# Three stages of one kernel on new schedules

## The diff under test

In the transformer each engine's order in a period is new. TensorE turns the result of the tile two back, instead of one back; it turns q and k of the next tile right after the weights, with the value projection and the gated network's matmuls in between; the mean and the variance stand near the end of the period, and the gated network runs one period later. VectorE, ScalarE and GpSimd follow with the same steps in an order that fits it; GpSimd's layer norm now comes first in a period. The ternary network is written anew: one period for a sequence, with hidden matmuls of sequence t, mean of t-1, output and variance of t-2 on TensorE; x is split in a high and a low part for two single-pass matmuls with the exact ternary weights; the sums of four tiles are halved on GpSimd and VectorE ahead of the mean and variance matmuls; the layer norm's weight is folded into the projection, its bias into one column; the inverse deviation is a logarithm, an exponential and a correction step, and it scales the output of the projection instead of the hidden values. Retention is the same in both.

The diff, cut to its core (TensorE's and GpSimd's order in the transformer; of the ternary network only new lines):

```diff
 
         def half(t):
 
-            return (t - 1) // 2 if is_tile(t - 1) and t % 2 == 0 else None
+            return (t - 2) // 2 if is_tile(t - 2) and t % 2 == 1 else None
 
         def layer_of(n):
             return n // (SEQS * TPS)
 
         turns, use = [], {}
         for t in range(FIRST_PERIOD, PERIODS):
-            if job(t, 4) is not None:
-                turns.append(("out", job(t, 4)))
-            if job(t, 2) is not None:
-                turns.append(("var", job(t, 2)))
             if is_tile(t):
                 turns.append(("max", t))
-            if job(t, 1) is not None:
-                turns.append(("mean", job(t, 1)))
+            if is_tile(t - 2):
+                turns += [("on", t - 2, 0), ("on", t - 2, 1)]
+            if job(t, 5) is not None:
+                turns.append(("out", job(t, 5)))
             if is_tile(t):
                 turns += [("pt", t, 0), ("pt", t, 1)]
+            if is_tile(t + 1):
+                turns += [("qk", t + 1, 0), ("qk", t + 1, 1)]
+            if job(t, 4) is not None:
+                turns += [("gate", job(t, 4), 0), ("val", job(t, 4), 0)]
+            if is_tile(t + 1):
+                turns += [("qk", t + 1, 2), ("qk", t + 1, 3)]
+            if job(t, 4) is not None:
+                turns += [("gate", job(t, 4), 1), ("val", job(t, 4), 1), ("gate", job(t, 4), 2), ("val", job(t, 4), 2)]
+            if job(t, 2) is not None:
+                turns.append(("mean", job(t, 2)))
             if job(t, 3) is not None:
-                turns += [("gate", job(t, 3), 0), ("val", job(t, 3), 0)]
-            if is_tile(t - 1):
-                turns += [("on", t - 1, 0), ("on", t - 1, 1)]
-            if job(t, 3) is not None:
-                turns += [("gate", job(t, 3), 1), ("val", job(t, 3), 1), ("gate", job(t, 3), 2), ("val", job(t, 3), 2)]
-            if is_tile(t + 1):
-                turns += [("qk", t + 1, i) for i in range(4)]
+                turns.append(("var", job(t, 3)))
             if half(t) is not None:
                 turns.append(("wo", half(t)))
         for n, turn in enumerate(turns):
...
                 nc.gpsimd.memset(v2[:, :, 0, :], 0.0)
                 nc.gpsimd.memset(kt[:, :, 0:WIN], 0.0).then_inc(zeroed, 1)
                 for t in range(FIRST_PERIOD, PERIODS):
+                    if job(t, 4) is not None:
+                        layer_norm(job(t, 4))
                     if is_tile(t + 1):
                         refine(t + 1)
                         scale(t + 1, 0)
                         add(t + 2, 0)
                         add(t + 2, 1)
                         bound(t + 2)
-                    if job(t, 2) is not None:
-                        layer_norm(job(t, 2))
                     if (t + 4) % TPS == 0 and (t + 4) // TPS < NJ:
                         low_x((t + 4) // TPS)
                     l, rest = divmod(t + 3, SEQS * TPS)
...
                 for t in range(FIRST_PERIOD, PERIODS):
                     if is_tile(t):
                         score(t)
-                    if job(t, 4) is not None:
-                        mlp_output(job(t, 4))
                     if is_tile(t + 2):
                         project(t + 2, 0)
                         project(t + 2, 1)
-                    if job(t, 2) is not None:
-                        variance(job(t, 2))
                     if is_tile(t):
                         turn_max(t)
-                    if is_tile(t - 1):
-                        weigh(t - 1)
+                    if is_tile(t - 2):
+                        turn_result(t - 2, 0)
+                        turn_result(t - 2, 1)
                     if is_tile(t):
                         shift(t)
                     if is_tile(t + 2):
                         project(t + 2, 2)
                         project(t + 2, 3)
-                    if job(t, 1) is not None:
-                        mean(job(t, 1))
+                    if job(t, 5) is not None:
+                        mlp_output(job(t, 5))
+                    if is_tile(t - 1):
+                        weigh(t - 1)
                     if is_tile(t):
                         weights_across(t, 0)
                         weights_across(t, 1)
-                    if job(t, 3) is not None:
-                        hidden(job(t, 3), 0)
-                    if is_tile(t - 1):
-                        turn_result(t - 1, 0)
-                        turn_result(t - 1, 1)
-                    if job(t, 3) is not None:
-                        hidden(job(t, 3), 1)
+                    if is_tile(t + 1):
+                        turn_qk(t + 1, 0)
+                        turn_qk(t + 1, 1)
+                    if job(t, 4) is not None:
+                        hidden(job(t, 4), 0)
                     if is_tile(t + 1):
                         project_v(t + 1, 0)
+                        turn_qk(t + 1, 2)
+                        turn_qk(t + 1, 3)
+                    if job(t, 4) is not None:
+                        hidden(job(t, 4), 1)
+                    if is_tile(t + 1):
                         project_v(t + 1, 1)
+                    if job(t, 4) is not None:
+                        hidden(job(t, 4), 2)
+                    if job(t, 2) is not None:
+                        mean(job(t, 2))
                     if job(t, 3) is not None:
-                        hidden(job(t, 3), 2)
-                    if is_tile(t + 1):
-                        for i in range(4):
-                            turn_qk(t + 1, i)
+                        variance(job(t, 3))
                     if half(t) is not None:
                         output(half(t))
 
...
+            @block.gpsimd
+            def _(pool):
+                def low(i):
+                    pool.wait_ge(hi_ready, i + 1)
+                    if i >= 2:
+                        pool.wait_ge(fc_done, MT * (i - 1))
+                    nc.gpsimd.tensor_tensor(xlo[:, i % 2, :], xn(i), xhi[:, i % 2, :].bitcast(FP32),
+                                            ALU.subtract).then_inc(lo_ready, 1)
+
+                def sum_hidden(i):
+                    pool.wait_ge(gelu_done, MT * (i + 1))
+                    if i >= 2:
+                        pool.wait_ge(mean_done, i - 1)
+                    nc.gpsimd.tensor_tensor(gs[:, i % 2, :, :], g[:, i % 3, 0:2, :], g[:, i % 3, 2:4, :],
+                                            ALU.add).then_inc(gsum_done, 1)
+
+                def refine(i):
+
+                    x = cor[:, i % 2, :]
+                    pool.wait_ge(cor_ready, i + 1)
+                    nc.gpsimd.tensor_tensor(x, x, rst[:, :], ALU.mult).then_inc(newton, 1)
+                    pool.wait_ge(newton, 3 * i + 1)
+                    nc.gpsimd.tensor_scalar(x, x, -0.5, 1.5, ALU.mult, ALU.add).then_inc(newton, 1)
+                    pool.wait_ge(newton, 3 * i + 2)
+                    nc.gpsimd.tensor_tensor(x, x, rst[:, :], ALU.mult).then_inc(newton, 1)
+
+                low(0)
+                for t in range(PERIODS):
+                    if is_seq(t + 1):
+                        low(t + 1)
+                    if is_seq(t):
+                        sum_hidden(t)
+                    if is_seq(t - 2):
+                        refine(t - 2)
+                def hidden(i):
+                    pe.wait_ge(lo_ready, i + 1)
+                    for j in range(MT):
+                        if i:
+                            pe.wait_ge(gelu_done, MT * (i - 1) + j + 1)
+                        wj = wt[:, j * 128:(j + 1) * 128]
+                        nc.tensor.matmul(bank(j), wj, xhi[:, i % 2, :], start=True, stop=False)
+                        nc.tensor.matmul(bank(j), wj, xlo[:, i % 2, :], start=False, stop=True).then_inc(fc_done, 1)
+
+                def mean(i):
+                    pe.wait_ge(gsum_done, i + 1)
+                    if i:
+                        pe.wait_ge(centered, MT * i)
+                    for k in range(2):
+                        last = nc.tensor.matmul(bank(4), ones4[:, :], gs[:, i % 2, k, :], start=(k == 0), stop=(k == 1))
+                    last.then_inc(mean_done, 1)
+
+                def variance(i):
+                    pe.wait_ge(ssum_done, i + 1)
+                    if i:
+                        pe.wait_ge(cor_ready, i)
+                    for k in range(2):
+                        last = nc.tensor.matmul(bank(5), ones4[:, :], ss[:, k, :], start=(k == 0), stop=(k == 1))
+                    last.then_inc(var_done, 1)
+
+                def output(i):
+                    pe.wait_ge(centered, MT * (i + 1))
+                    if i >= 2:
+                        pe.wait_ge(scaled_out, i - 1)
+                    for j in range(MT):
+                        last = nc.tensor.matmul(bank(6 + i % 2), wp[:, j, :], g[:, i % 3, j, :],
+                                                start=(j == 0), stop=(j == MT - 1))
+                    last.then_inc(proj_done, 1)
+
```

(222 more changed lines are left out.)

41 lines of the change are left out of this document (10 added, 31 removed).

## The program it belongs to

```python
xn = layernorm(x)                                   # x: 8 sequences x 512 tokens x 128
x = x + retention(xn) + transformer(xn)             # retention: 16 heads of 8, a decayed state per token
xn = layernorm(x)
x = x + softmax_attention(xn) + ternary(xn)

def transformer(x):                                 # six layers, 16 heads of 64, window of 32
    for i in range(6):
        s = shift_tokens(x)
        q, k, v = split(s @ Wqkv[i])                # 128 -> 3 x 1024
        q, k = rotary(l2norm(q) * q_scale), rotary(l2norm(k) * k_scale)
        x = softmax_window(q, k, v) @ Wo[i] + x
        n = layernorm(shift_tokens(x)) * g + b
        a, gate = split(n @ W1[i] + b1[i])          # 128 -> 2 x 341
        x = (a * gelu(gate)) @ W2[i] + b2[i] + x

def ternary(x):                                     # weights cut to -1, 0, 1
    h = gelu(x @ cut(W_fc).T)                       # 128 -> 512
    return (layernorm(h) * ln_w + ln_b) @ cut(W_proj).T
```

## Where the time went without the edit

| what | before |
|---|---|
| time of the kernel, median of 3 | 5069.25 us |
| the profiled execution's own time, and its span | 5103.3 us, 5101.5 us |
| busy over the span: TensorE, VectorE, ScalarE, GpSimd | 82%, 59%, 53%, 45% |
| the transformer, scores of one tile to those of four tiles on (2005.8 to 2083.28 us) | 77.5 us |
| starts of successive 128x512 single-pass matmuls in it (L1319) | 0.235 us apart |
| one 128x512 matmul of full fp32 in it (L1438, two instructions) | 1.02 us |
| longest single wait of VectorE's first subtraction in the ternary network (L1919) | 45.1 us |

### Profiler output for the unedited kernel

One profiled execution on the slowest core, in us unless ns is written; L12 is line 12 of the kernel. 1 busy time (PEld: TensorE's weight loads), 2 busy tenths in 40 slices (PEclk: granted clock), 3 DMA queues, 4 the chain that ended last, 5 costly groups with the idle time before them and its releaser, 6 DMA issues. The chain is left out here.

```text
span 5101.5 us, 160385 instructions
## 1 busy us (share of the span) xinstructions
PE 4206.7 (82%) x69250; PEld 2795.4 (55%) x69442; DVE 2997.8 (59%) x4429; ACT 2678.9 (53%) x4886; POOL 2320.4 (45%) x2090
## 2 busy tenths in 40 slices
PE   4868888888888888888888888888888884688866
PEld 2646666666666666666666666666666661222222
DVE  4446565666566666666656665666566554577624
ACT  4235555555555555555555555556555552466643
POOL 0245555555555555555555555555555541111000
PEclk6779999999999999999999999999999996699878
DMA  0022222222222222222222232222222221211000
GB/s 21 3 76 78 57 60 59 61 73 57 62 61 60 75 63 56 67 60 74 56 64 57 56 88 52 61 56 62 65 58 58 59 58 34 31 30 26 14 9 12
DMA packets 161947, 271.56 MB, mean 53 GB/s; under 512 B 40004, under 2 KB 49220, under 8 KB 159972
## 3 DMA queue, kind: packets, MB, share of 16 engines
q1 hardware_dynamic: 161256, 261.39, 20.3%
HBM read 23.96 MB, written 4.19 MB: 6 GB/s over the span
## 5 line engine op out<-in xcount | busy, mean ns | idle before, releaser
L1262 POOL TENSOR_TENSOR tr_qm<-tr_qm,tr_qn 128x1024 f32<-128x1024 f32 x384 | 912.7, 2377 | 816.1 <-DVE tr_qn L1536 816.1
L1651 ACT ACTIVATE tr_sqr<-ps 128x512 f32<-128x512 f32 x768 | 457.8, 596 | 1017.7 <-PE ps L1319 985.8
L1256 POOL TENSOR_TENSOR tr_qm<-tr_qm,tr_rn 128x1024 f32<-128x1024 f32 x384 | 722.7, 1903 | 15.0
L1553 DVE TENSOR_REDUCE tr_nmx<-ps 128x8 f32<-128x512 f32 x384 | 247.5, 686 | 699.8 <-PE ps L1361 678.1
L1533 DVE TENSOR_TENSOR tr_qm<-ps,tr_rope 128x512 f32<-128x512 f32 x768 | 527.3, 687 | 187.7 <-ACT tr_sqr L1651 180.2
L1319 PE MATMUL ps<-tr_whi,tr_xhi 128*128 128x512 f32 x1152 | 557.0, 484 | 48.1 <-POOL tr_wlo L1277 28.0
L1536 DVE TENSOR_TENSOR tr_qn<-ps,tr_rope 128x512 f32<-128x512 f32 x768 | 522.9, 681 | 0.0
L1421 PE MATMUL ps<-ident,tr_qm 128*128 128x128 f32 x3072 | 433.0, 281 | 71.3 <-ACT tr_kt L1695 58.4
L1319 PE MATMUL ps<-tr_wlo,tr_xhi 128*128 128x512 f32 x1152 | 470.4, 408 | 0.4 <-issue 0.3
L1319 PE MATMUL ps<-tr_whi,tr_xlo 128*128 128x512 f32 x1152 | 469.3, 407 | 0.0
L1544 DVE TENSOR_REDUCE tr_ss<-tr_sqr 128x16 f32<-128x1024 f32 x384 | 452.4, 1210 | 0.0
(11 more groups left out here) (216 smaller groups left out, 7411.0 us busy)
## 6 DMA issues: line engine op xcount, KB each, us to landing
tr_v<-tr_tv SPq DMA_DIRECT2D x1152, 128.0 KB
tr_v<-tr_tv SPq DMA_DIRECT2D x672, 64.0 KB
tr_wraw<-in_tr_wqkv SPq DMA_DIRECT2D x6, 1536.0 KB, 6.6
tr_xs<-xa SPq DMA_DIRECT2D x48, 128.0 KB, 2.6
tr_xf<-xa SPq DMA_DIRECT2D x48, 128.0 KB, 2.6
tr_xs<-xa SPq DMA_DIRECT2D x48, 127.8 KB, 3.6
tr_xf<-xa SPq DMA_DIRECT2D x48, 127.8 KB, 3.6
sm_qs<-sm_hi SPq DMA_DIRECT2D x64, 64.0 KB
```

What stands on the lines that cost most here:

```text
L1256: nc.gpsimd.tensor_tensor(x, x, rn[:, n % 2, i, :].unsqueeze(2).broadcast_to([128, HEADS, DH]), ALU.mult).then_inc(scaled, 1)
L1262: nc.gpsimd.tensor_tensor(x, x, qn[:, 2 * i:2 * i + 2, :], ALU.add).then_inc(add_done, 1)
L1651: nc.scalar.activation(sqr[:, i, :], PK[i % 2], ACT.Square).then_inc(sq_done, 1)
```

## On the chip

New time over old: 0.9037, so faster.

The kernel takes 4592.07 us (median of four runs, 4570.16 to 4602.76) against 5078.56 us before, a ratio of 0.9037 with a 95% interval from 0.8991 to 0.9084. The forecast was 4750 us, with 4620 us as its lower end: the direction was right, and the gain of 486.5 us between the medians was half as large again as forecast. The table compares the two profiled executions; the one of the kernel before was 24.7 us longer than its median, so the difference there is 508.6 us.

A forecast was written before the change was run, and what follows sets the result against it. The prediction took TensorE to bound the transformer and latency the ternary network. Its terms summed as 5069 - 215 (transformer) - 105 (ternary network), about 4750 us, between 4620 and 4880.

The forecast's parts named there:

- the waits for copies and for the mean: Transformer, TensorE: the new order removes the wait for the centred x and most of the query-copy wait; key-copy wait stays.
- 4.5 us for each of 48 sequences: Transformer: TensorE's reduced waits save 4.5 us per sequence, 48 times, about 215 us.
- The rival that did not come: Transformer: earlier q/k turns wait for GpSimd's scaling, 2 us in 192 periods, 384 us; about 5390 us; chance of slower 0.04.
- 105 us less: Ternary network: latency-bound 216 us becomes a pipeline of 11 us periods of TensorE work, about 110 us, saving 105 us.

## Looking back

### Why the forecast was right on the direction and too small

**Main cause.** In the transformer the new order takes away TensorE's waits: it idles 175.2 us there in place of 486.8, and the stage goes from 3864.4 to 3468.3 us. With the new order alone, and the old ternary network, the kernel took 4711.54 us, a ratio of 0.9252 (0.9224 to 0.9279) to before. The other 125.2 us are the ternary network's, of which 100.8 are its pipeline: with the pipeline undone and the new operations kept, that stage took 205.5 us, against 104.7 with it and 229.9 before.

**Right: the waits for copies and for the mean.** The forecast took the new order to remove the waits for the query copy and the centred x. The first fell from 96.4 us to 0.7, the second from 75.7 us to nothing. Undoing the parts one at a time brings them back: with q and k turned at the end of the period again, the transformer took 248.5 us more, and TensorE waited 50.7 us for the query copy before the scores; with the mean ahead of the turned weights again, 107.0 us more, and the wait for the centred x was back with 55.9 us. Both runs cost more than these waits: the late q and k also made the gated network wait 66.1 us for its normalized input. The forecast of 4.5 us for each of 48 sequences, 215 us, is near what the waits with a named engine lost, 239.1 us (311.6 of idle time less 72.5 of issue); it was estimated as a whole and not wait by wait, so the closeness is in part luck.

**Wrong: that term left out what the profile calls issue.** The step that failed is "4.5 us less per sequence, 48 times: about 215 us" as the whole of the transformer's gain; the stage gained 396.1 us. TensorE's waits for nothing that the profile shows fell from 127.1 to 54.6 us, 72.5 us that stood in no term. They sit in and behind the blocks of 128 small matmuls, each with its weight load. Before, two projections and one turn lay between the scores' block and the values' block; after, four projections, the turned results and the shift. With the values' matmuls put back after the turned maximum and nothing else changed, these waits rose to 177.3 us and the transformer took 226.4 us more. With only that move made in the kernel before, they fell to 60.5 us.

What TensorE waits for there is most likely its instructions. The profile's row of the instruction queue has 551 packets and 9.03 MB before, 16.4 KB each, which is one for each 257 of the 141,692 instructions that the trace has of TensorE. Of the issue waits of 0.8 us or more in the transformer, 49 of 58 before, all 36 after, and 75 of 79 with the values' matmuls put back ended 1.2 to 1.6 us behind the end of such a transfer; of moments picked at random about one in twenty would, with a transfer every 7 to 8 us. That is a coincidence in time, close as it is, and not a test: no run changed the instructions' size or their supply. The Trainium skill, in Runtime: NRT & Kernel Launch, section Instruction fetch mechanics, says that the instruction memory is refilled in blocks of 16 KiB, 256 instructions; by that, 128 matmuls and 128 weight loads would be one block, an estimate from that section's figure. The packet size agrees. The same section of the Trainium skill calls the cost of crossing such a boundary mostly hidden; that agrees too, as the transformer before has 493 transfers and 58 issue waits of 0.8 us or more, but these 58 took 101.5 us.

**Wrong: busy time was taken as fixed.** The forecast had no term for it. TensorE's busy time in the transformer fell by 84.5 us with the same matmuls. The granted clock of the stage and the busy time go together in these runs; the time at 1.2 GHz, half of full speed, is from the clock's own record in each trace:

| transformer of | idle, us | granted clock | at 1.2 GHz, us | busy, us |
|---|---|---|---|---|
| the kernel after | 175.2 | 1.00 | 10.2 | 3293.1 |
| new order, old ternary network | 192.3 | 1.00 | 10.2 | 3282.0 |
| the mean early again | 262.6 | 0.99 | 58.0 | 3312.7 |
| q and k turned late again | 371.6 | 0.99 | 109.2 | 3345.2 |
| the kernel before | 486.8 | 0.98 | 143.3 | 3377.6 |
| the values' matmuls early again | 306.4 | 0.97 | 232.1 | 3388.3 |
| the kernel before, values' matmuls late | 501.0 | 0.97 | 245.8 | 3397.2 |

The clock accounts for most of the 84.5 us and not for all: 133.1 us less at half speed can give back at most 66.6 us, and the source of the other 18 us or more is open. The clock does not follow the total of the idle time: with the values' matmuls early, TensorE idles less than in the kernel before, and has the lower clock. One timeline of that run shows what comes ahead of a drop: after an issue wait of 2.00 us TensorE goes on at full rate for about 2 us, then the granted clock is 0.60 on average for 4.3 us and a matmul of 0.39 us takes 0.63, and then the clock is 1.00 again. The clock's own record in the trace of before has 40 such drops from 2.4 to 1.2 GHz in the transformer, and in 31 of them the longest wait shortly ahead was an issue wait, in 8 the wait for the centred x; after, there are 3 drops. Not every long wait has a drop behind it: before, 36 of the 91 waits of 1 us or more had one within 10 us, after 3 of 32. That the waits make the clock fall is read from this order in time; no run changed the clock alone. The Trainium skill, TensorE: Matmul & The Clock Gate, section What's actually happening, says that "the default state is throttled, and activity releases the throttle"; the drops after waits agree.

**The parts do not add up.** Undone one at a time, the three parts cost 248.5, 107.0 and 226.4 us, 581.9 in all, more than the 396.1 that they bring together; and the move of the values' matmuls made alone in the kernel before gave no gain: the transformer was 33.7 us longer, in one run. There the turned results, now ahead of the shift, met the PSUM bank of the variance and waited 101.0 us for its correction. In the new order as a whole, mean and variance stand last in their periods, and the turned results wait 17.4 us in all, for the copy of the maximum.

**The rival that did not come.** The slower outcome needed the earlier q and k turns to wait for GpSimd's scaling. From the first scores to the last, the list of TensorE's waits after has no step of GpSimd.

**The ternary network.** The forecast had 105 us less, from a period of 11 us bound by TensorE. It is 125.2 us, with a period of about 9.2 us in which TensorE is busy for 7.9 to 9.2, and ScalarE and GpSimd for about 8; that TensorE bounds it is not shown. The term was right in kind and a little small: it started from 216 us where the stage took 229.9, and ended at 110 where it took 104.7.

The shortfall of the forecast, 320 us against 508.6 between the two profiles, is thus 84.5 of busy time, of which the clock can be at most 66.6, 72.5 of issue, 24.1 of named waits and 20.2 of the ternary network, less 12.7 that the other stages took more. Ahead of the transformer 1.6 were gained; 5.3 were lost at the end of the transformer behind the last scores, which has one period more in the new order, and 9.1 in the softmax attention, whose code is unchanged: 564.2 us before, 573.3 after, 566.4 with the new order alone; its cause is open.

### What to carry to other kernels

When TensorE bounds a stage, add up all its waits, the ones named issue too, and allow for more behind the long ones, since the clock can fall after them. Blocks of many small matmuls did better here apart, with large ones between them; and an order in which every small result goes through few banks must be judged as a whole, since a good move on its own can meet another step's bank.

### What was not expected of the hardware

TensorE most likely ran out of instructions: 128 small matmuls with their loads take 1.5 us when nothing is in the way, and where two such blocks stood close together TensorE waited up to 2.9 us within the second (120.6 us in 108 waits); the waits of 0.8 us or more in and around these blocks nearly all ended 1.2 to 1.6 us behind the end of an instruction transfer (75 of 79). And waits of 1.2 to 3.5 us, half of them under 2 us, stood ahead of the 40 drops to half the clock in a stage that is 87% busy (3377.6 of 3864.4 us); the drops last 143.3 us in all, against 10.2 us after.
